# Two transformer layers on one core: projections that begin with their high parts, bias additions and transposes placed elsewhere

## The edit

A projection no longer takes the three passes in turn for each of the four blocks of rows. It does all four high x high steps, then four high x low (of `x`) steps, then four low (of the weights) x high steps, and its waits are split accordingly. The plan is told that low tiles and low weights may come later by `LOW_TILES` and `LOW_WEIGHTS`. The bias additions of layer 0 may begin at 40 us at the earliest in the plan. The second filler has 3 matmuls in place of 7; of the four transposes of the second batch, two are done ahead of `q1` and two between its halves (before: two between its halves and two behind it). Many constants of the plan have other values, so that the order of the visits differs throughout.

```diff
-SIGNAL = {'pe': 0.22, 'act': 0.204, 'dve': 0.167, 'pool': 0.162, 'sp': 0.02}
-TRANSFER = 2.575
+SIGNAL = {'pe': 0.267, 'act': 0.193, 'dve': 0.027, 'pool': 0.205, 'sp': 0.02}
+TRANSFER = 3.158
...
+BIAS_FROM = 40.0
...
+LOW_TILES, LOW_WEIGHTS = 0.7, 1.5
...
         if l == 0 and end["xn_made", l, b] == TT:
-            add_bias(l, b, xn)
+            add_bias(l, b, BIAS_FROM)
...
-        pe_step(max([free] + [filled(name, s) for name, s in zip(names, xslots)] + [end["split", c] for c in cs]),
+        pe_step(max([free] + [filled(name, s) - LOW_TILES for name, s in zip(names, xslots)]
+                    + [end["split", c] - LOW_WEIGHTS for c in cs]),
                 "proj", 0, n, cs, xslots)
...
-    prologue = (filler(WARM) + ln_0 + filler(7) + ln_1[:1] + row + q0 + parted(q1, two_1[0]) + two_1[1:] + scaled[0][:1] + q2 + w_first_values()
+    prologue = (filler(WARM) + ln_0 + filler(3) + ln_1[:1] + row + q0 + two_1[:1] + parted(q1, two_1[1]) + scaled[0][:1] + q2 + w_first_values()
                 + scaled[0][1:] + parted(q3, *w_turn_values()))
...
                     if part == 0:
                         wait_pair(n)
-                        pe.wait_ge(split_done, max(n_split[c] for c in cs))
-                        pe.wait_ge(g_freed, x_free_count[s])
+                        pe.wait_ge(whi_done, max(n_whi[c] for c in cs))
+                        pe.wait_ge(xhi_done, x_high[s]["turned"])
+                        if x_high[s]["scaled"]:
+                            pe.wait_ge(nhi_done, x_high[s]["scaled"])
...
-                        kt, (a, c) = step // 3, splits[step % 3]
+                        kt, (a, c) = step % KT, splits[step // KT]
...
-                    last = two_tiles(3 * KT, lambda i: operands_of(part, i), lambda i: operands_of(1 - part, i), True)
+                    for m in range(3):
+                        if part == 0 and m == 1:
+                            pe.wait_ge(g_freed, x_free_count[s])
+                        elif part == 0 and m == 2:
+                            pe.wait_ge(split_done, max(n_split[c] for c in cs))
+                        last = two_tiles(KT, lambda i: operands_of(part, m * KT + i),
+                                         lambda i: operands_of(1 - part, m * KT + i), True)
```

More of the change, by code:

```diff
@@ L94 @@
           "recip": 0.45, "norm": 0.75, "hlo": 0.7, "nmul": 1.4, "nlo": 0.7}
-POOL_US = {'wlo': 1.27, 'xbias': 1.238, 'mask': 0.442}
+POOL_US = {'wlo': 1.236, 'xbias': 1.238, 'mask': 0.442}
 SP_US = {"wload": 0.43, "losave": 0.4, "loback": 0.4, "qkout": 0.4, "qkin": 2.5, "kin": 2.5, "mout": 0.8, "min": 0.8,
@@ L98 @@
 US = {"pe": PE_US, "act": ACT_US, "dve": DVE_US, "pool": POOL_US, "sp": SP_US}
-SIGNAL = {'pe': 0.22, 'act': 0.204, 'dve': 0.167, 'pool': 0.162, 'sp': 0.02}
-TRANSFER = 2.575
+SIGNAL = {'pe': 0.267, 'act': 0.193, 'dve': 0.027, 'pool': 0.205, 'sp': 0.02}
+TRANSFER = 3.158
 HALF_TILE = 0.69
-QK_WRITE, QK_READ = 8.188, 7.254
+QK_WRITE, QK_READ = 8.393, 6.451
 O_WRITE, O_READ = 4.045, 7.825
-R_WRITE, R_READ = 4.0, 3.647
+R_WRITE, R_READ = 4.0, 3.764
 BIAS_READ = 8.0
+BIAS_FROM = 40.0
 ROW_WRITE, ROW_READ = 4.0, 5.0
-BIAS_APART = 8.501
-EARLY = 2.73
-LATE = 8.042
+BIAS_APART = 8.971
+EARLY = 1.994
+LATE = 6.86
 LOAD_AHEAD = 25
 TAIL = 39.847
-O_AT = 10.459
+O_AT = 10.277
 QK_AT = 0
 VISIT_SPAN = 0.859
-T_LATER = 1.193
-PV_AT = 0.376
-BETWEEN = 4.601
+T_LATER = 1.123
+PV_AT = 0.384
+BETWEEN = 4.635
 S_APART, T_APART = 1.84, 0.505
-LN_AT = (0.04, 0.63)
-X_AT = (12.2, 18.09)
-Q_AT = 1.963
+LN_AT = (0.04, 0.55)
+X_AT = (11.64, 17.97)
+Q_AT = 2.446
 OCTET_AT = (13.67, 15.66, 17.8, 18.37, 22.66, 23.8, 25.8, 27.8)
 SECOND_OCTET = 66.0
-HOLD = {2: 6.2, 3: 21.2}
-V_AT_STAGE = (13.02, 23.449)
+HOLD = {2: 8.1, 3: 21.5}
+V_AT_STAGE = (13.33, 23.39)
 NEAR = 0.098
 EASE_APART = 2
-EASE = (-0.62, 2.65, 1.3, 0.0, 0.38, 0.0, 0.0, 0.0, -1.51, 0.0, 0.0, 0.0, 0.0, 5.46, 1.29, 0.86, 1.88, -0.65)
+EASE = (-0.62, 2.65, 1.3, 0.0, 0.19, 0.0, 0.0, 0.0, -1.51, 0.0, 0.0, 3.96, 0.0, 5.46, 1.29, -1.22, 1.88, -0.65)
+LOW_TILES, LOW_WEIGHTS = 0.7, 1.5
 X_LOADED = (3.5, 9.0)
@@ L329, in early_two @@
             if end["xn_made", 0, b] == TT:
-                add_bias(0, b, xn)
+                add_bias(0, b, BIAS_FROM)
                 end["bv"] = place("sp", max(v for k, v in end.items() if k[0] == "xbias"), "bv") + BIAS_READ
@@ L371, in proj_ready @@
     def proj_ready(names, xslots):
-        return max([pair_free(), chunk_ready(2)] + [filled(name, s) for name, s in zip(names, xslots)])
+        return max([pair_free(), chunk_ready(2) - LOW_WEIGHTS]
+                   + [filled(name, s) - LOW_TILES for name, s in zip(names, xslots)])
     def proj(names, xslots, evacuate):
@@ L984, in two_layers @@
         writes = {0: 0, 1: 0}
+        high_made = {slot: {"turned": 0, "scaled": 0} for slot in range(2)}
+        x_high = {}
         slot_of_g = {s[1]: s[3] for s in SE if s[0] == "xhi"}
@@ L993, in two_layers @@
                 writes[slot] = n_g_free[g]
+                high_made[slot]["turned"] = max(high_made[slot]["turned"], n_xhi[g])
             elif s[0] == "swap":
@@ L996, in two_layers @@
                 writes[s[1]] = n_nlo[(s[1], KT - 1)]
+                high_made[s[1]]["scaled"] = n_nhi[(s[1], KT - 1)]
             elif s[0] == "proj":
@@ L999, in two_layers @@
                     x_free_count[s] = max(writes[slot] for slot in s[4])
+                    x_high[s] = {how: max(high_made[slot][how] for slot in s[4]) for how in ("turned", "scaled")}
                 for slot in s[4]:
```

## The program it belongs to

```python
xn = _layernorm(x)
x = x + attn0(xn, Wq, Wkv, Wo, bo) + ffn0(rms_normed(xn) * ln_w, gate_w, up_w, down_w)
xn = _layernorm(x)
x = x + attn1(xn, Wq, bq, Wk, bk, Wv, bv, Wo, bo) + ffn1(xn, W_gate, W_up, W_down)
# attn: 32 heads of 16, causal softmax over 512 tokens; layer 0 has 8 groups of keys and values
# ffn:  down(silu(gate(xn)) * up(xn)), 1792 hidden units in layer 0 and 1376 in layer 1
```

## The kernel as it stood

| what | value |
|---|---|
| time, median of three | 764.68 us |
| profiled execution: time, span | 764.61 us, 762.5 us |
| TensorE busy in the span | 742.5 us (97%) |
| VectorE, ScalarE, GpSimd busy | 68%, 51%, 52% |
| TensorE busy, 0.00 to 7.50 us | 4.42 us, granted clock 1.00 |
| TensorE busy, 7.50 to 30.00 us | 17.92 of 22.50 us, granted clock 0.92 |
| TensorE busy, 30.00 to 60.00 us | 27.08 of 30.00 us, granted clock 1.00 |
| TensorE busy, 60.00 to 200.00 us | 139.81 of 140.00 us, granted clock 1.00 |
| TensorE busy, 200.00 to 700.00 us | 495.46 of 500.00 us, granted clock 1.00 |

### Profiler output for the unedited kernel

The page is one execution under the profiler, slowest core; times in us unless marked ns, Lnnn a source line. Parts: engine busy times, 40 slices in busy tenths (PEclk is TensorE's granted clock), DMA queues, the critical chain, the costliest instruction groups (busy, mean ns, idle before and its releaser), DMA issues.

```text
span 762.5 us, 18395 instructions
## 1 busy us (share of the span) xinstructions
PE 742.5 (97%) x6991; PEld 576.7 (76%) x6991; DVE 517.9 (68%) x1519; ACT 387.8 (51%) x564; POOL 397.4 (52%) x548
## 2 busy tenths in 40 slices
PE   6999999999999999999999999999999999999997
PEld 3777887877877787787777777787777777778686
DVE  7686886596776669756585988675576777763323
ACT  3343265556554464545565555545546555644541
POOL 4554455465554554454383645455577654545541
PEclk9999999999999999999999999999999999999999
DMA  6587644564636354456757474747775668733341
GB/s 201 162 192 182 172 129 118 157 142 137 149 109 152 112 118 137 113 143 171 191 158 188 126 160 142 164 152 176 210 151 163 160 177 208 164 88 114 98 140 56
DMA packets 68011, 114.01 MB, mean 150 GB/s; under 512 B 20940, under 2 KB 20940, under 8 KB 65612
## 3 DMA queue, kind: packets, MB, share of 16 engines
q1 hardware_dynamic: 63316, 104.46, 53.4%
q10 hardware_dynamic: 4608, 8.39, 3.0%
HBM read 87.30 MB, written 25.44 MB: 148 GB/s over the span
## 4 chain that ended last, share of the span: by engine, by line
PE 90%; DVE 3%; DMA 2%; SPq 1%; issue 1%; POOL 1%; ACT 1%; DVEq 0%; POOLq 0%; ACTq 0%
PE pair L1537 70%; PE pair L1686 9%; PE pair L1652 6%; PE pair L1670 5%; DMA qk_scratch<-qk_parts 2%; POOL w_lo L1200 1%; DMA bias_all<-bo_in 1%; DVE pair L1480 1%; SPq L1053 0%; PE pair L1558 0%; DVE xt_lo L1410 0%; DVE qk_parts L1417 0%; ACT qk_parts L1278 0%; SPq L1049 0%; ACT p L1236 0%
## 5 line engine op out<-in xcount | busy, mean ns | idle before, releaser
L1200 POOL TENSOR_TENSOR w_lo<-w_raw,w_hi 128x512 fp32r<-128x512 f32 x201 | 260.6, 1309 | 105.7 <-ACT w_hi L1243 105.7
L1480 DVE CUSTOM_DVE_ANT_0 pair<-pair,causal 128x128 f32<-128x128 f32 (+3 forms) x512 | 236.9, 520 | 77.3 <-PE pair L1652 76.8
L1223 POOL TENSOR_SCALAR_AFFINE_SELECT p<-p 128x256 f32<-128x256 f32 (+1 forms) x320 | 114.3, 380 | 234.5 <-ACT p L1236 234.0
L1236 ACT ACTIVATE p<-pair 128x1024 f32<-128x1024 f32 x160 | 164.0, 1026 | 121.0 <-PE pair L1670 114.3
L1537 PE MATMUL pair<-xt_hi,w_hi 64*128 64x512 f32 x1024 | 206.9, 396 | 8.2 <-POOL w_lo L1200 3.7
L1537 PE MATMUL pair<-xt_lo,w_hi 64*128 64x512 f32 x1024 | 203.5, 389 | 0.0
L1537 PE MATMUL pair<-xt_hi,w_lo 64*128 64x512 f32 x1024 | 203.2, 388 | 0.0
L1243 ACT ACTIVATE w_hi<-w_raw 128x512 fp32r<-128x512 f32 x201 | 119.2, 626 | 27.9 <-PE pair L1537 24.4
L1537 PEld LDWEIGHTS pair<-xt_hi,w_hi 64*128 64x128 f32 x1024 | 98.9, 185 | 33.2 <-issue 7.3
L1537 PEld LDWEIGHTS pair<-xt_hi,w_lo 64*128 64x128 f32 x1024 | 98.9, 185 | 19.0
L1537 PEld LDWEIGHTS pair<-xt_lo,w_hi 64*128 64x128 f32 x1024 | 99.0, 185 | 16.0
(11 more groups left out here) (81 smaller groups left out, 633.7 us busy)
## 6 DMA issues: line engine op xcount, KB each, us to landing
w_raw<-weights_in SPq DMA_DIRECT2D x201, 256.0 KB, 3.3
qk_scratch<-qk_parts SPq DMA_DIRECT2D x48, 256.0 KB, 3.6
q_op<-qk_scratch SPq DMA_DIRECT2D x32, 256.0 KB, 4.8
o_scratch<-o_t ACTq DMA_DIRECT2D x32, 256.0 KB, 3.8
q_op<-qk_scratch SPq DMA_DIRECT2D x32, 128.0 KB, 5.2
context<-o_scratch SPq DMA_DIRECT2D x16, 256.0 KB
inverse<-r_scratch SPq DMA_DIRECT2D x16, 256.0 KB
k_op<-qk_scratch SPq DMA_DIRECT2D x16, 256.0 KB, 6.8
```

The source lines that it names most:

```text
L1200: pool.tensor_tensor(w_lo[:, c % SPLIT, :], w_raw[:, c % RAW, :], w_hi[:, c % SPLIT, :].bitcast(F32), ALU.subtract).then_inc(split_done, 1)
L1223: pool.affine_select(out=view, in_=view, compare_op=ALU.is_ge, fill=0.0, base=0, pattern=[[0, n], [1, P]] if n == 2 else [[1, P]], channel ...
L1236: act.activation(p32[:, j % PRING:j % PRING + 2, :], pairs[slot_of[n]][:, :, :], ACT.Exp, scale=SCALE).then_inc(exp_done, 1)
L1480: last = dve.tensor_tensor_reduce(out=bank[:, at:at + n], in0=bank[:, at:at + n], in1=causal[:, 512 - n:], scale=1.0, scalar=LOWEST, op0=A ...
```

## Forecast, written ahead of the run

The prediction took TensorE as the bound, almost never idle behind 60 us. Terms of 4.4 + 1.6 + 1.7 = 7.7 us, less 2 us given back, left 5.7 us: 759.0 us, range 755.8 to 762.6.

## On the chip

Run time went down by 1.2%.

The changed kernel takes 754.25 us (median of four runs, 754.12 to 755.0), against 764.5 us for the kernel before beside it: a ratio of 0.9876, 95% interval 0.9861 to 0.9890. The profiled span went from 762.5 to 752.0 us.

What follows compares the result with a forecast made beforehand.

Steps and rivals of the forecast that it cites:

- its sum of 7.7: Removable time in the head: 4.4 us of earlier start, 1.6 of slow clock and 1.7 of waiting for low tiles.
- First projection 4.4 us earlier: At the prologue's handover, the first projection should start near 13 us in place of 17.40, about 4.4 us earlier.
- 1.6 us of slow clock: In the first projection, 24 matmuls slowed after idle time lose 1.6 us; most of it should go.
- 1.7 us of waiting for the second batch's low tiles: Later in the head, this 1.7 us wait should shrink, since the transposes move forward by half a projection.
- 2 us given back to the store of queries and keys: In the head, an earlier prologue meets the 11.8 us store sooner and ScalarE holds back scaled tiles: 2 us lost.
- The visits to come out even: In the long stretch, the rearranged visits were expected to bring neither gain nor loss.
- The order of three passes inside a projection costs the same either way.: Inside each projection, the changed order of the three passes was expected to make no difference in time.

## Looking back

### Why the prediction had the direction right and the size wrong

The kernel went from 764.5 to 754.25 us, 10.25 us faster; the forecast was 5.7 us, 759.0. The main cause of the measured outcome is that the head, all work up to the first attention visit, became 8.90 us shorter (71.69 to 62.79 us), and that the long stretch behind it, from the first visit to the last 300 matmuls, kept all of this and became 1.62 us shorter itself (651.93 to 650.31 us). It rests on two parts of the change: bias additions out of the way on GpSimd, and projections that start on their high parts. Taking either back in the changed kernel left 760.06 us (four additions early) or 759.86 us (old waits).

Against the forecast, 2 us that it gave back were not lost, the head gave 1.2 us more than its sum of 7.7, and the stretch 1.6 us where it had nothing: 5.7 and 4.8 make the 10.5 us between the two profiled runs. The give-back was the largest of these misses, but without it the forecast would have been 757.0, still 2.7 us too long.

- **First projection 4.4 us earlier.** Measured 4.98 (17.40 to 12.42). Right in kind. 0.44 of it is that the first transposes began earlier (9.96 to 9.52), as the input arrived sooner; both kernels issue the loads of the input in the same order and within 0.02 us at the same times, so this part is not shown to belong to the change. With the one bias addition moved alone in the old kernel the start was 13.96; with the old waits in the new kernel 13.64, after 1.2 us of waiting for low weights.
- **1.6 us of slow clock.** Measured 1.56: from the first to the second half of that projection took 4.67 us before and 3.11 after. A longer filler in the old kernel, which kept TensorE busy through most of the wait, gave the full-speed 3.02 us for the 24 matmuls, a granted clock of 1.00 from 7.5 to 30 us in place of 0.92, and 762.51 us where the kernel before took 763.79.
- **1.7 us of waiting for the second batch's low tiles.** It went, but not only because the transposes were moved by half a projection. The prediction left out that VectorE prepares this batch while GpSimd works. Three operations on 128x4 elements took 3.17 us beside GpSimd before and 0.48 after. With four bias additions put into GpSimd's gap of the changed kernel, where they held up no low weight, they took 3.14 us again, TensorE waited 3.13 us, and the time was 760.06 us, 5.8 above the changed kernel. The Trainium skill states the rule for this in "SBUF — State Buffer", section "Who interferes with whom": "only the shared port pair causes contention, and it's an exclusive lock", the pair being that of VectorE and GpSimd. The trace agrees: in the kernel before each of the three operations ended 0.02 us after the GpSimd operation of 1.3 us beside it.
- **2 us given back to the store of queries and keys.** This is the step that failed. ScalarE waited 2.0 us for that store before and for none after; the longest such store of the head landed in 6.7 us in place of 11.8. Nor were the 11.8 us a fixed price: in the old kernel with nothing but a longer filler the longest landed in 8.5 us, and ScalarE did not wait for it. Why it took 11.8 us in the execution that the prediction read stays open. Instead of meeting the store sooner, the scaling of the tiles began 7.6 us earlier (38.06 to 30.49 us), and the head kept its 7.7 us and 1.2 more. Of the 1.2 us, 0.6 came with the first projection; the next two terms fell 0.2 short, and 0.8 arose behind the start of the third projection, where TensorE's wait of 1.1 us for scaled tiles ahead of the first feed-forward projection, which the sum had left out, went too and the only new wait was 0.66 us for the copied values. That wait of 1.1 us stood behind the late store and was missing in the old kernel with the longer filler as well, so it too may belong to the one execution and not to the kernel. How much a late scaling can take is seen in the old kernel with one bias addition moved: its second projection was half done 4.99 us earlier, but at the first visit only 2.35 of this were left, after a 2.46 us wait behind the scaling, and the time was 762.31 us.
- **The visits to come out even.** Off by 1.6 us, and the words hide how much hangs on them. The new orders by themselves did not shorten the stretch: with the old waits under the orders of the changed kernel it took 654.29 us, and in the old kernel with the new constants alone 654.84, against 651.93 before. It is the split waits, with their order of passes, that take 4.0 us off it (654.29 to 650.31). With the old constants of the plan the changed kernel took 764.22 us: its first visit was still at 64.09 us, but the stretch behind was 9.1 us longer. With the new constants alone the old kernel took 768.45 us. So the constants are no gain of their own; with the rest of the change they keep the head's.
- **"The order of three passes inside a projection costs the same either way."** The matmuls cost the same (3.03 us for 24 with either), but the waits that come with the order do not: with the old waits and the old order of passes the changed kernel took 759.86 us, 5.6 more, of which 1.7 in the head and 4.0 through the long stretch, most of that where a projection had to wait up to 0.4 us for the end of its low weight. The prediction gave the split waits no worth behind the head.

These losses don't add up to the gain (5.6, 5.8 and 10.0 us from three parts of a change worth 10.25): the parts work through the same waits, and the orders were laid out for all of them together. What the moved transposes and the shorter filler do by themselves was not tried. The lengths of the stretch are those of one profiled run each.

### What to carry to other kernels

When an early wait goes, follow each engine's own chain to the next point where TensorE needs it, and ask which engine runs beside it: here GpSimd's bias additions, which nothing waited for, either pushed low weights into the time of three of VectorE's smallest operations or fell there themselves; these took over six times as long (3.17 us in place of 0.48), and they stood on the way to the next tiles. A wait read from one execution, like that for a store of 11.8 us here, may be gone in the next. Judge a kernel with a planned order as a whole: undoing one part while the order stays, or keeping the part with another's order, measures the misfit as well as the part. And a gain at the head is only worth what is left of it at the place where TensorE no longer waits; read it there, here at the first attention visit.

### What the runs showed of the hardware

- Three of VectorE's operations on 128x4 elements took 0.16 us each beside an idle GpSimd and 0.76 to 1.21 beside its 128x512 additions and subtractions of 1.3 us; each of the slow ones ended 0.02 us after the GpSimd operation beside it. Not every small operation was slowed: a reciprocal on 128x4 elements took 0.18 us either way, and a 128x512 statistics operation 0.68 beside a busy GpSimd and 0.69 beside an idle one.
- After an idle time of 3.69 us in the kernel before TensorE's next 24 matmuls took 4.62 us in place of about 3.0, its lower level (1.2 GHz) for part of them: single pairs took 0.70 us in place of 0.39. After one of 3.13 us (the changed kernel with four bias additions early) eight transposes still took 1.08 us, and the 24 matmuls behind them 4.55. The granted clock from 7.5 to 30 us was 0.92 in both. After an idle time of 1.19 us (the changed kernel with the projections' old waits) 24 matmuls took 3.08 us. In the old kernel with one bias addition moved, eight transposes after 2.46 us of idle time took 1.94 us, where after has 1.06.
